# A transformer chain on one core: one reciprocal of the query norms, narrower block-diagonal keys, fewer value operations, scores earlier on TensorE

## The edit

Four things are changed. `kmain` has 2 x 128 columns per row in place of 8 x 128: a mask `pmask` (the sum of the head mask over pairs) replaces the head mask, and each matmul over 32 rows reads the same 2 x 128 columns. In `turn`, VectorE's reciprocal and product are taken once over all 128 rows behind the last tile, in place of four times over 16 rows; numerators and norms are written as 32 rows, with ones for the unused ones. There, too, the additions that write values take both batches at once, and the ones are set by GpSimd. In `attend`, the scores of tile n+1 are issued in step n, in front of the last group of values.

```diff
-        kmain = [c.sb(n, [P, B, KC, HC, KMAIN], F32R) for n in ("kmain", "kmainl")]
+        kmain = [c.sb(n, [P, B, KC, 2, KMAIN], F32R) for n in ("kmain", "kmainl")]
 ...
                 for m in range(KC):
                     k0 = b * KEYS
                     eng.tensor_tensor(kmain[part][:, b, m],
-                                      kTs[part][:, m, None, k0:k0 + KMAIN].to_broadcast([P, HC, KMAIN]),
-                                      hmask[:, :, None].to_broadcast([P, HC, KMAIN]), ALU.mult)
+                                      kTs[part][:, m, None, k0:k0 + KMAIN].to_broadcast([P, 2, KMAIN]),
+                                      pmask[:, :, None].to_broadcast([P, 2, KMAIN]), ALU.mult)
                     eng.tensor_tensor(krest[part][:, b, m, :, 0:KREST],
                                       kTs[part][:, m, None, k0 + KMAIN:k0 + KEYS].to_broadcast([P, HC, KREST]),
                                       hmask[:, :, None].to_broadcast([P, HC, KREST]), ALU.mult)
 ...
             normalise(0)
+            dve.wait_ge(s_hm, 3)
+            dve.tensor_reduce(pmask[:], hmask[:].rearrange("p (g j) -> p j g", j=2), AX.X, ALU.add).then_inc(s_pm, 1)
             dve.wait_ge(s_w, 112)
             dve.wait_ge(s_kv, 1)
 ...
-        ksel = c.sb("ksel", [P, KC, B, H])
-        qsel = c.sb("qsel", [P, KC, H])
+        ksel = c.sb("ksel", [P, KC, B, RW])
+        qsel = c.sb("qsel", [P, KC, RW])
 ...
         def numerator(blk):
-            return slice(RW * blk, RW * blk + H)
+            return slice(RW * blk, RW * (blk + 1))
 
         def denominator(blk):
             at = (blk + 1) % NB
-            return slice(RW * at, RW * at + H)
+            return slice(RW * at, RW * (at + 1))
 ...
+            pool.wait_ge(s_z, 2)
+            pool.memset(vmain[:, :, :, ONE], 1.0).then_inc(s_z, 1)
+            for j in range(HB):
+                pool.wait_ge(s_z, 3 + j)
+                pool.memset(vrest[RW * j:RW * j + KREST, :, :, j, ONE], 1.0).then_inc(s_z, 1)
+            pool.wait_ge(s_z, 7)
             pool.memset(ksel[:].rearrange("p m b h -> p (m b h)"), 0.0).then_inc(s_z, 1)
-            pool.memset(qsel[:].rearrange("p m h -> p (m h)"), 0.0).then_inc(s_z, 1)
+            pool.memset(qsel[:, :, 0:H], 0.0)
+            pool.memset(qsel[:, :, H:RW], 1.0).then_inc(s_z, 1)
             pool.memset(later[:], 0.0).then_inc(s_z, 1)
             pool.tensor_scalar(gident[:], keep.ident[:], keep.gates[:, 2:3], None, ALU.mult).then_inc(s_gi, 1)
-            pool.memset(rank[:], -1.0).then_inc(s_z, 1)
             pool.memset(unit[:], 1.0).then_inc(s_z, 1)
 ...
                 wait(pe, s_qn, blk)
-                wait(pe, s_rk, blk)
 ...
                 act.wait_ge(s_qsm, blk + 1)
-                wait(act, s_rk, blk)
                 act.activation(qn[numerator(blk), :], psR[denominator(blk), 1, :], ACT.Sqrt).then_inc(s_qn, 1)
 ...
-            for b in range(B):
-                dve.tensor_tensor(vmain[:, b, :, 0:DH], psT[:, b, 0:D].rearrange("p (h d) -> p h d", d=DH),
-                                  bv[:].rearrange("p (h d) -> p h d", d=DH), ALU.add)
-                dve.memset(vmain[:, b, :, ONE], 1.0)
-                for j in range(HB):
-                    rows = slice(RW * j, RW * j + KREST)
-                    dve.tensor_tensor(
-                        vrest[rows, b, :, j, 0:DH],
-                        psC[rows, b, 0:D].rearrange("p (g j d) -> p g j d", j=HB, d=DH)[:, :, j, :],
-                        bv[rows, :].rearrange("p (g j d) -> p g j d", j=HB, d=DH)[:, :, j, :], ALU.add)
-                    ins = dve.memset(vrest[rows, b, :, j, ONE], 1.0)
+            dve.tensor_tensor(vmain[:, :, :, 0:DH], psT[:, :, 0:D].rearrange("p b (h d) -> p b h d", d=DH),
+                              bv[:].rearrange("p (h d) -> p h d", d=DH)[:, None].to_broadcast([P, B, H, DH]),
+                              ALU.add)
+            for j in range(HB):
+                rows = slice(RW * j, RW * j + KREST)
+                biases = bv[rows, :].rearrange("p (g j d) -> p g j d", j=HB, d=DH)[:, :, j, :]
+                ins = dve.tensor_tensor(
+                    vrest[rows, :, :, j, 0:DH],
+                    psC[rows, :, 0:D].rearrange("p b (g j d) -> p b g j d", j=HB, d=DH)[:, :, :, j, :],
+                    biases[:, None].to_broadcast([KREST, B, NG, DH]), ALU.add)
             ins.then_inc(s_ve, 1)
+            dve.wait_ge(s_hm, 3)
+            dve.tensor_reduce(pmask[:], hmask[:].rearrange("p (g j) -> p j g", j=2), AX.X, ALU.add).then_inc(s_pm, 1)
 ...
-            def rank_block(blk):
-                rows = numerator(blk)
-                dve.wait_ge(s_qn, blk + 1)
-                dve.reciprocal(qn[rows, :], qn[rows, :]).then_inc(s_top, 1)
-                dve.wait_ge(s_top, blk + 1)
-                dve.tensor_tensor(rank[rows, :], psR[rows, 0, :], qn[rows, :], ALU.mult).then_inc(s_rk, 1)
-
-            for i in range(NT + 7):
+            for i in range(NT + 1):
                 if i < NT:
                     add_rows(i)
                 if i == 1:
                     means()
                 if 0 <= i - 1 < NT:
                     statistics(i - 1)
-                if 0 <= i - 6 < NT and (i - 6) % BT == BT - 1:
-                    rank_block((i - 6) // BT)
+            dve.wait_ge(s_qn, NB)
+            dve.reciprocal(qn[:], qn[:]).then_inc(s_top, 1)
+            dve.wait_ge(s_top, 1)
+            dve.tensor_tensor(rank[:], psR[:, 0, :], qn[:], ALU.mult).then_inc(s_rk, 1)
 ...
-                if not isinstance(i, int) or i < TB:
+
+                def scores(n):
+                    b = n % B
                     pe.wait_ge(s_q1, 2 * n + 2)
                     wait(pe, s_sub, 5 * n - 1)
                     for m in range(KC):
                         for part, (q, keys) in enumerate(((q1, kmain[0]), (q1, kmain[1]), (q1l, kmain[0]))):
                             for g in range(NG):
-                                rows, heads = slice(RW * g, RW * (g + 1)), slice(2 * g, 2 * g + 2)
+                                rows = slice(RW * g, RW * (g + 1))
                                 mm = pe.matmul(psS[:, g, m * 2 * KMAIN:(m + 1) * 2 * KMAIN], q[rows, b, m, :],
-                                               keys[rows, b, m, heads, :].rearrange("p h k -> p (h k)"),
+                                               keys[rows, b, m].rearrange("p h k -> p (h k)"),
                                                start=(part == 0), stop=(part == 2))
+                    mm.then_inc(s_s, 1)
+
+                if n == 0:
+                    scores(0)
+                if i < TB:
+                    wait(pe, s_sub, 5 * n)
+                    for m in range(KC):
+                        keys = [part[:, b, m].rearrange("p h w -> p (h w)") for part in krest]
+                        mm = split_product(pe, psS[:, NG, :].rearrange("p (g m x) -> p m g x", m=KC, x=2 * RW)[:, m],
+                                           [((q1[:, b, m, :], q1l[:, b, m, :]), keys)])
                     mm.then_inc(s_s, 1)
                 if have2:
                     pe.wait_ge(s_cu, n2 + 1)
                     for g in range(NG):
                         mm = pe.transpose(psO[:, g * P:(g + 1) * P], cu[:, b, g * P:(g + 1) * P], keep.ident[:])
                     mm.then_inc(s_tc, 1)
-                if not isinstance(i, int) or i < TB:
-                    wait(pe, s_sub, 5 * n)
-                    for m in range(KC):
-                        keys = [part[:, b, m].rearrange("p h w -> p (h w)") for part in krest]
-                        mm = split_product(pe, psS[:, NG, :].rearrange("p (g m x) -> p m g x", m=KC, x=2 * RW)[:, m],
-                                           [((q1[:, b, m, :], q1l[:, b, m, :]), keys)])
-                    mm.then_inc(s_s, 1)
                 a = (b - 1) % B
 
 
 ...
                     weights(4)
                     if have2:
                         output()
+                    if n + 1 < NT:
+                        scores(n + 1)
                     values(3)
                     pe.wait_ge(s_pte, 5 * n1 + NG + 1)
                     for g in range(NG):
 ...
                 elif have2:
                     context()
                     output()
+                if n == 0:
+                    scores(1)
 
             steps(pe, step, LAG)
```

More of the change, by code:

```diff
@@ L236, in project @@
         hmask = c.sb("hmask", [P, HC])
+        pmask = c.sb("pmask", [P, 2])
         xn = c.sb("xn", [P, 2, BT, D])
@@ L246, in project @@
         s_hm = c.sem("hm")
+        s_pm = c.sem("pm")
         s_kv = c.sem("kv")
@@ L304, in _ @@
             pool.wait_ge(s_kp, 2)
+            pool.wait_ge(s_pm, 1)
             block_diagonal(pool, 1)
@@ L424, in _ @@
             normalise(1)
-            dve.wait_ge(s_hm, 3)
+            dve.wait_ge(s_pm, 1)
             block_diagonal(dve, 0)
@@ L516, in _ @@
                 sp.dma_start(rows8[:, n % DEEP, :], token_rows[:, n, :]).then_inc(s_a[n % DEEP], 16)
```

(37 more changed lines are left out.)

## The program it belongs to

```python
x = x + tanh(g_xattn[0]) * L0_xattn(layernorm(x), ctx, ctx, ...)
x = x + tanh(g_ffn[0]) * L0_ffn(layernorm(x), ...)
x = x + tanh(g_xattn[1]) * L1_xattn(layernorm(x), ctx, ctx, ...)
x = x + tanh(g_ffn[1]) * L1_ffn(layernorm(x), ...)

# L0_xattn
scores = einsum('bhqd,bhkd->bhqk', qh, kh) * scale
ctx = einsum('bhqk,bhkd->bhqd', softmax(scores), vh)
return merge(ctx) @ Wo.T + bo

# L1_xattn: only the queries with the highest mean cosine get a context
q_norm = q / norm(q); k_norm = k / norm(k)
mean_scores = einsum('bhqd,bhkd->bhqk', q_norm, k_norm).mean(-1)
_, top_idx = top_k(mean_scores, max(1, L_q // 5))
...
context = zeros.at[bidx, hidx, top_idx].set(ctx_sel)
return merge(context) @ Wo.T + bo
```

## Baseline

| | before |
|---|---|
| time, median of 3 | 1932.86 us |
| the profiled execution: its time / its span | 1933.89 / 1931.8 us |
| mean granted TensorE clock | 0.933 |
| busy PE / DVE / ACT / POOL | 84% / 60% / 46% / 49% |

### One profiled run, no edit

The page is one execution under the profiler, slowest core; times in us unless marked ns, Lnnn a source line. Parts: engine busy times, 40 slices in busy tenths (PEclk is TensorE's granted clock), DMA queues, the critical chain, the costliest instruction groups (busy, mean ns, idle before and its releaser), DMA issues. The chain is left out here.

```text
span 1931.8 us, 35551 instructions
## 1 busy us (share of the span) xinstructions
PE 1625.6 (84%) x11276; PEld 1240.7 (64%) x11277; DVE 1165.4 (60%) x3249; ACT 889.8 (46%) x2105; POOL 945.3 (49%) x967
## 2 busy tenths in 40 slices
PE   3799787799999999957239985899999989999985
PEld 2577534577667777634026663788888778788874
DVE  6488578333333333366768866777777767777752
ACT  1577431233333333313126653666666656666651
POOL 4234422577677777647011116654556444555430
PEclk8899898899999999978659996999999999999998
DMA  2244321286675548354020003000002020000001
GB/s 77 95 152 138 114 81 29 85 252 212 196 224 176 174 145 256 122 206 148 0 92 2 1 2 101 1 1 1 2 1 76 14 95 1 1 1 1 2 1 44
DMA packets 84963, 160.47 MB, mean 83 GB/s; under 512 B 19372, under 2 KB 61408, under 8 KB 81760
## 3 DMA queue, kind: packets, MB, share of 16 engines
q1 hardware_dynamic: 66016, 103.69, 17.0%
q0 software_dynamic: 18816, 55.07, 8.7%
HBM read 115.81 MB, written 42.81 MB: 82 GB/s over the span
## 5 line engine op out<-in xcount | busy, mean ns | idle before, releaser
L1855 PE MATMUL ex_psG<-dp_wgu,ex_xT 128*128 x672 | 244.1, 486 | 0.9 <-SPq L1785 0.7
L1898 DVE TENSOR_TENSOR ex_hd<-ex_sg,ex_psG 128x176 f32<-128x176 f32 x168 | 56.8, 338 | 279.4 <-ACT ex_sg L1885 279.4
L2263 POOL TENSOR_TENSOR tl_ta<-tl_ta,tl_tb 128x512 f32<-128x512 f32 x64 | 84.6, 1323 | 285.3 <-DVE tl_tb L2615 285.3
L1828 POOL DMA_INDIRECT moe_outs<-ex_yo,ex_idxs x168 | 165.9, 988 | 88.3 <-issue 53.4
L1822 POOL DMA_INDIRECT ex_xg<-moe_rows,ex_idxb x168 | 163.2, 971 | 52.1 <-issue 45.1
L1861 PE MATMUL ex_psD<-dp_wd,ex_hT 128*128 x672 | 172.6, 379 | 0.6 <-ACT ex_hT L1880 0.6
L1861 PEld LDWEIGHTS ex_psD<-dp_wd,ex_hT 128*128 128x128 f32 x672 | 127.6, 190 | 44.8 <-issue 0.8
L1855 PEld LDWEIGHTS ex_psG<-dp_wgu,ex_xT 128*128 128x128 f32 x672 | 114.3, 190 | 64.7 <-issue 15.0
L2503 ACT ACTIVATE tf_pm<-tf_pm,tl_nb,tl_rqk 128x256 f32<-128x256 f32 x256 | 151.0, 594 | 9.8 <-DVE tl_nb L2646 9.3
L1079 ACT ACTIVATE ad_pT<-ad_psT 128x512 f32<-128x512 f32 x160 | 92.0, 595 | 99.3 <-PE ad_psT L991 99.3
L2257 POOL TENSOR_TENSOR tf_pm<-tf_pm,tl_ri 128x1024 f32<-128x1024 f32 x64 | 126.1, 1989 | 4.1 <-DVE tl_ri L2653 4.1
(11 more groups left out here) (411 smaller groups left out, 4493.1 us busy)
## 6 DMA issues: line engine op xcount, KB each, us to landing
dp_wgu<-L_ffn_guT SPq DMA_DIRECT2D x64, 352.0 KB
tu_rows<-moe_outs SPq DMA_DIRECT2D x16, 1024.0 KB
dp_wd<-L_ffn_dT SPq DMA_DIRECT2D x64, 176.0 KB
ad_raw<-tf_split SPq DMA_DIRECT2D x16, 426.5 KB
tfw_hi<-ad_high SPq DMA_DIRECT2D x16, 426.5 KB, 5.0
tfw_lo<-ad_low SPq DMA_DIRECT2D x16, 426.5 KB, 2.9
ea_wqkv_hi<-tfw_hi SPq DMA_DIRECT2D x2, 1536.0 KB, 6.3
ea_wqkv_lo<-tfw_lo SPq DMA_DIRECT2D x2, 1536.0 KB, 9.4
```

The costliest lines, as they stand in the source:

```text
L1828: pool.indirect_dma_start(out=dp.outs, out_offset=bass.IndirectOffsetOnAxis(ap=idxs[:, u.s:u.s + 1], axis=0), in_=yo[:, u.s, :], in_offset ...
L1855: mm = pe.matmul(psG[:, a.par, 0:2 * EI], xT[:, a.par, k, :], wgu[:, bass.ds(expert_a % RING, 1), k, :], start=(k == 0), stop=(k == KC - 1))
```

## On the chip

Faster: a run takes 1.5% less time than it did.

| | before | after |
|---|---|---|
| time, median | 1932.55 us (4 runs) | 1903.03 us (4 runs, 1902.63 to 1904.32) |
| ratio, 95% interval | | 0.985 (0.9833 to 0.9867) |
| span of the profiled execution | 1931.8 us | 1901.0 us |
| projection of layer 0, from the low part of the keys (`pj_kTl`) to the next stage | 32.9 us | 23.8 us |
| attend stage of layer 0 | 164.6 us | 162.2 us |

The kernel is 29.5 us faster. The four stages give 9.1 + 2.4 + 15.3 + 5.5 = 32.3 us. What lies ahead of them, between them and behind them is 1.5 us longer in this pair of traces, and the change hardly touches it. An attend stage is counted from GpSimd's clearing of `ad_pr` to the last statistics of x.

What follows compares the result with a forecast made beforehand. The prediction took the kernel as a sequence of stages, each bound by its own chain. Savings of 11 us (attention), 5 (projection) and 11 (turn stage), 27 in all, gave 1906 us, range 1896 to 1919.

Steps and rivals of the forecast that it cites:

- Turn stage, 11 us expected: Turn stage of layer 1: two mid-loop reciprocals gone, 4.5 us each, 9 in all, plus 2 us from lighter other work.
- less GpSimd work and fewer value operations: Turn stage of layer 1: fewer value operations and less GpSimd work were to give 2 us more.
- Projection, 5 us expected: Projection of layer 0: quarter-width key writes, about 0.4 us for 1.41, four times, remove TensorE's 4.99 us idle: 5 us.
- the one wait of 4.99 us: Projection of layer 0: TensorE's idle time for normalised rows behind VectorE's key writes; all was to go, 5 us.
- Attend stages, 11 us expected: Attention loops of both layers: scores put in front save 0.4 us a step, over 28 steps 11 us.
- the 0.68 us in which TensorE idles for the normalised context: Attention step: TensorE's wait, read in layer 0; some 0.3 us was to stay, limiting the gain to 0.4 us.
- VectorE's 1.42 us in front of the maxima: Attention step: VectorE idles 1.42 us for queued scores; this wait was to go, without giving its full length.
- The way to slower: Attention steps: merged value's copy and transposes, unhidden, add 1 us each, +32 against 16 saved: 1949 us; slower 0.03.

## Looking back

### Why the prediction was right in sum and off in its terms

The forecast was 1906 us, the measured time is 1903.03: 29.5 us faster where 27 were expected. Two causes of about equal size carry most of it. VectorE no longer takes two reciprocals of query norms between the additions of tiles: each held it 5.8 us with its waits, and with only the reciprocals merged the loop over tiles went from 62.3 to 52.3 us and the kernel from 1933.65 to 1924.35 us. And the block-diagonal keys are written with a quarter of the columns, by VectorE and beside it by GpSimd: with only the keys narrow the projection went from 32.9 to 23.9 us and the kernel from 1933.65 to 1921.12 us, about 3 us of it in a stage that the keys don't touch. The earlier scores come next: alone they took 7.7 us off the two attend stages and 6.8 off the kernel. All three directions were forecast as they came; none of the three sizes was. That the sum came near is in part luck: the turn stage and the projection gave 4.3 and 4.1 us more than forecast, the attend stages 3.1 us less, and of the 32.3 us in the stages the whole kernel shows 29.5.

**Turn stage, 11 us expected, 15.3 measured.** The forecast gave each of the two reciprocals 4.5 us and 2 us to all else. It took 1.2 us off each for TensorE's queries and cosines, which would be exposed. The reciprocals alone brought 10.0 in the loop, and then nothing was exposed: VectorE's two waits for this work are 1.79 us each, where they were 1.78 and 1.97. What gave time back were VectorE's additions, 36.7 us in place of 32.7, as more of them fell beside GpSimd's wide writes. Only in the full change, with the keys narrow too, do the two waits grow to 3.08 and 2.62 us, 1.95 us in all. The term for "less GpSimd work and fewer value operations" was mis-sized: the part up to the first addition is 1.3 us shorter (7.6 to 6.3 us), and the rest of the change, which in the loop is the narrow keys, brings 3.8 us on top of the reciprocals, 13.8 against 10.0. With the four reciprocals left in place the narrow keys bring only 0.8 in the loop, as VectorE's waits grow from 12.5 to 15.8 us. The granted clock rose with it, from 0.81 to 0.94 over the loop (both a mix of its levels of 1.2 and 2.4 GHz), so that the same 143 matmuls were busy for 36.2 us in place of 41.7; before, TensorE stood idle for 5 us at each of the two reciprocals. The value operations by themselves weren't tried.

**Projection, 5 us expected, 9.1 measured.** The step that failed is the sum: it priced VectorE's own four writes and the one wait of 4.99 us behind them, and left out what GpSimd's writes at the same time do to VectorE. The price itself was low as well: a write of 256 columns was put at 0.4 us and takes 0.61 to 0.75. With only GpSimd's low part of the keys narrow, which nobody waits for there, the kernel was already 4.8 us faster (1933.65 to 1928.82), as four normalisations fell from 4.75 to 2.19 us. TensorE had waited for these for 3.51 us ahead of the second block, as this row of the kernel before shows:

```profile
34.41 1.97 PE L338 MATMUL pj_psT<-keep_ident,pj_xn 128*128 128x128 f32 x8 [3.51 <-DVE pj_xn L397]
```

After the change it waits 1.33 us there, and not at all ahead of the third block. These two waits make 7.2 of the 9.1 us. Most of the rest goes with TensorE's clock: over ten microseconds from the third block's transposes on, it was granted 0.85 before, behind the 4.99 us of idle time, and 1.00 (2.4 GHz) after, behind work without a gap; that block's eight transposes took 1.04 us in place of 1.97.

The Trainium skill, page "SBUF — State Buffer", section "SBUF: two separate sides", states that VectorE and GpSimd share a pair of SBUF ports as an exclusive lock: whichever starts first, a GpSimd operation or a VectorE operation that needs the pair (one in a two-port mode, or one with two SBUF inputs beside a GpSimd operation that reads SBUF), holds it for the whole instruction, and the other fully blocks. This case's traces agree: beside four GpSimd operations (2.00, 0.58, 1.94 and 0.58 us) the four normalisations took 0.41, 1.99, 0.62 and 1.98 us, 4.75 in all, and the two long ones ended 0.15 us after GpSimd's two wide ones; four alone take 1.33.

**Attend stages, 11 us expected, 7.9 measured.** The claim was that putting the scores in front leaves a gain of 0.4 us a step in both layers. It is 0.05 in layer 0 (9.27 to 9.22) and 0.28 in layer 1 (9.48 to 9.20), 4.6 us over 14 steps each; the other 3.3 lie in the first and last steps, which weren't followed further. The step that failed is the wait: of the 0.68 us in which TensorE idles for the normalised context, only some 0.3 were to stay, yet 0.55 us stayed, and 0.18 came up in front of the merged values' transposes, for which ScalarE has to copy first. That is 0.05 us more than before in layer 0; in layer 1 the wait went from 0.88 to the same 0.73 us. The rest of TensorE's order got 0.10 to 0.12 us a step shorter, which wasn't followed further. The forecast looked only at the normalised context, and only at layer 0; in layer 1 that context comes 0.21 us later, behind the product with the mask of kept queries. But the first values also need ScalarE's copy of the first transposed weights. In the kernel before, that copy ended only some 0.2 us ahead of the context of layer 0. With the merged values' transposes directly in front of these weights, it ends last, in both layers. Two runs show it: with 0.21 us taken out of the normalisation in layer 1 the step stayed at 9.21 us, and with the first weights transposed ahead of the merged values the steps became 9.06 and 9.27 us, the context ending last again. VectorE's 1.42 us in front of the maxima went as forecast, and came back as two waits: some 0.89 us in front of its reciprocal in both layers, and in front of the addition to x 0.48 us in layer 0 and 0.27 in layer 1. What is left of the 1.42 us is each layer's gain per step.

**The way to slower** was that the merged values' copy and transposes would show, 1 us a step. The copy showed as 0.18 us, since the remainder's scores, some 0.7 us, now stand where the scores of the next tile stood and hide the rest.

The three parts measured alone give 12.5 + 9.3 + 6.8 = 28.6 us, near the 29.5 of the whole. That the sum fits doesn't prove the terms: the transformer stage, which none of the three touches, is 3.1, 2.1 and 1.7 us shorter in their traces than before, while it is 0.2 us longer in the full change, and the 3.0 us that only keys and reciprocals together bring, with the 1.3 us ahead of the loop, make up for part of it.

### What to carry to other kernels

Price an operation on GpSimd also by what VectorE does in the same microseconds: compare the mean of one VectorE operation with and without GpSimd beside it, as here 1.19 and 0.33 us for a normalisation, before calling GpSimd's work free. When one wait is taken away, list every input of the next instruction, not the one that the profile names: here a copy on ScalarE ended 0.2 us ahead of the named one and took over. And two gains in one loop aren't independent: what one alone gives back to a wait, both together may keep.

### What the runs showed of the hardware

A reciprocal of 512 columns on VectorE takes 3.34 us on 16 rows and 3.35 on 128, where a product of the same size takes 0.69; so four blocks of rows in one operation cost what one block costs. The hold-up between VectorE and GpSimd goes both ways: a GpSimd write of 1024 columns takes 1.94 to 2.00 us beside VectorE's normalisations, which wait for it, and 2.87 us where VectorE's own write of 1024 columns (1.55 us) had started first. And a wait of TensorE cost more than its own length: with 4.99 us of idle time in front, the third block of the projection started at a lower granted clock (0.85 over ten microseconds, where it is 1.00 after), which added 0.93 us in its first eight transposes alone.
